# Sixteen batches of post-LN attention and a mixture of experts on one core: squares on ScalarE, constants moved out of VectorE, one DMA for the maxima, copies on VectorE, a new written-out order

## The diff under test

1. `a_sum` is split. A new step `a_sq` on ACT squares the unrotated projection straight from PSUM (activation Square with scale 8 to the power -0.5) into `sq1`, which has nine columns per head, the ninth preset to the constant; `a_red` on DVE sums nine columns, and `a_pow` waits for that alone. `a_rope` now waits for `a_sq` too, and `a_add` adds the two parts of the rotation. The squares (L1243) and L1249 are gone.
2. L1339, L1340 and L1412 are gone from DVE. POOL adds the constants itself, in one instruction ahead of `c_pow` and one ahead of `f_pow`; the factor (1 + EPS) goes into `gain2`, computed once.
3. `d_m` issues one DMA for all 16 rows; the waits count 16 instead of 64.
4. The second copies of both stacks are made by DVE: three copies in `a_stack`, two in `d_stack`.
5. `g_row` waits for the last two batches of its plan instead of for the last two scatters ahead of it.
6. `ORDER` is replaced as a whole: 3143 steps become 2741. Of `w_fill` 297 are left of 731, in 61 groups, the largest of 28 (ahead of `a_qT` of batch 0 and ahead of `d_xT` of batch 0).

| `w_fill` in the order | before | after |
|---|---|---|
| ahead of `a_xT` of batch 0, from there to `a_qkv` of batch 0 | 6, 2 | 22, 8 |
| ahead of `d_mT` of batch 0 | 143 | 180 |
| from there to `d_mT` of batch 15 | 503 | 94 |
| behind it | 85 | 23 |

`p_parts` moves from the middle of batch 2's scores, ahead of `d_kTc` and `d_qTc` of batch 0, to the middle of batch 0's scores, and `a_pow` of batch 2 comes directly behind the sums, well ahead of `c_mo` of batch 0.

```diff
@@ constants
-              slotrow=SLOTS, half=HA)
+              slotrow=SLOTS, half=HA, more=2 * T)
+        more=rows([EPS] * T + [EPS * EPS / (1.0 + EPS)] * T),
@@ SP
             def d_m(n):
                 sp.wait_ge(n_s.sem, n_s.upto(n, "mT"))
-                for i in range(4):
-                    sp.dma_start(qs2[32 * i + 24:32 * i + 25, n % 2, :, :], mT2[4 * i:4 * i + 4, n % 2, :]
-                                 ).then_inc(m_in[n % 2], 16)
+                sp.dma_start(qs2[24:P:32, n % 2, :, :], mT2[:, n % 2, :]
+                             ).then_inc(m_in[n % 2], 16)
...
-                for n in scattered[s][-2:]:
+                for n in (PLANS[k][0] - 1, PLANS[k][0]):
                     wait_turn(sp, rows_out[n % 2], n, 2, 16 * T)
@@ ACT
+            def a_sq(n):
+                act.wait_ge(a_t.sem, a_t.upto(n, "qkv"))
+                wait(act, a_m, n - 1, "sum")
+                nc.scalar.activation(sq1[:, :, :, 0:HD], bank("a_qkv", n)[:].rearrange("p (t h e) -> p t h e", t=T, e=HD)[:, :, 0:HT, :],
+                                     ACT.Square, scale=float(HD) ** -0.5).then_inc(a_q.sem, 1)
...
+                    nc.scalar.activation(gain2[:], ln_cols[:, 0:1], ACT.Identity, scale=(1.0 + EPS) ** -0.5
+                                         ).then_inc(gain_s.sem, 1)
@@ DVE
             def a_rope(n):
-                dve.wait_ge(a_t.sem, a_t.upto(n, "qkv"))
+                dve.wait_ge(a_q.sem, a_q.upto(n, "sq"))
...
-            def a_sum(n):
+            def a_add(n):
                 dve.wait_ge(a_v.sem, a_v.upto(n, "in"))
                 nc.vector.tensor_tensor(rot1[:], rot1[:], sw1[:], ALU.add).then_inc(a_v.sem, 1)
-                dve.wait_ge(a_v.sem, a_v.upto(n, "rot"))
-                nc.vector.tensor_tensor(sw1[:], rot1[:], rot1[:], ALU.mult).then_inc(a_v.sem, 1)
-                dve.wait_ge(a_v.sem, a_v.upto(n, "sq"))
-                nc.vector.tensor_reduce(ss1[:], sw1[:].rearrange("p t (h e) -> p (t h) e", e=HD), X, ALU.add
-                                        ).then_inc(a_v.sem, 1)
-                dve.wait_ge(a_v.sem, a_v.upto(n, "sum"))
+
+            def a_red(n):
+                dve.wait_ge(a_q.sem, a_q.upto(n, "sq"))
                 wait(dve, a_p, n - 1, "rms")
-                nc.vector.tensor_scalar(ms1[:], ss1[:], 1.0 / HD, EPS, ALU.mult, ALU.add).then_inc(a_v.sem, 1)
+                nc.vector.tensor_reduce(ss1[:], sq1[:].rearrange("p t h e -> p (t h) e"), X, ALU.add
+                                        ).then_inc(a_m.sem, 1)
...
+            def a_stack(n):
+                dve.wait_ge(a_v.sem, a_v.upto(n, "lo"))
+                s4 = stack1[:].rearrange("p (t h) (a e) -> p t h a e", t=T, e=HD)
+                nc.vector.tensor_copy(s4[:, :, 0:NH, 1:3, :], s4[:, :, 0:NH, 0::3, :])
+                nc.vector.tensor_copy(s4[:, :, NH:, 1, :], s4[:, :, NH:, 3, :])
+                nc.vector.tensor_copy(s4[:, :, NH:, 2, :], s4[:, :, NH:, 0, :]).then_inc(a_v.sem, 1)
...
-                nc.vector.tensor_scalar(ve1[:, 0, :], mv1[:, n % 2, :, 1], EPS, None, ALU.add).then_inc(c_v.sem, 1)
-                nc.vector.tensor_scalar(ve1[:, 1, :], mv1[:, n % 2, :, 1], 1.0 + EPS, EPS * EPS, ALU.mult, ALU.add
-                                        ).then_inc(c_v.sem, 1)
...
+            def d_stack(n):
+                dve.wait_ge(d_v.sem, d_v.upto(n, "lo"))
+                nc.vector.tensor_copy(stack2[:, 0:HQ, HD:2 * HD], stack2[:, 0:HQ, 0:HD])
+                nc.vector.tensor_copy(stack2[:, HQ:, 2 * HD:3 * HD], stack2[:, HQ:, 0:HD]).then_inc(d_v.sem, 1)
...
-                nc.vector.tensor_scalar(ve3[:], mv3[:, :, 1], EPS, None, ALU.add).then_inc(f_v.sem, 1)
@@ POOL
             def a_pow(n):
-                pool.wait_ge(a_v.sem, a_v.upto(n, "ms"))
+                pool.wait_ge(a_m.sem, a_m.upto(n, "sum"))
                 wait(pool, a_v, n - 1, "qn")
-                nc.gpsimd.tensor_tensor(rs1[:], ms1[:], half, ALU.pow).then_inc(a_p.sem, 1)
+                nc.gpsimd.tensor_tensor(rs1[:], ss1[:], half, ALU.pow).then_inc(a_p.sem, 1)
...
             def c_pow(n):
-                pool.wait_ge(c_v.sem, c_v.upto(n, "ve1"))
+                pool.wait_ge(c_v.sem, c_v.upto(n, "mv"))
+                nc.gpsimd.tensor_tensor(ve1[:], mv1[:, n % 2, :, 1].rearrange("p (a t) -> p a t", a=1).broadcast_to([P, 2, T]),
+                                        const["more"].rearrange("p (k t) -> p k t", t=T), ALU.add).then_inc(c_p.sem, 1)
...
             def f_pow(n):
-                pool.wait_ge(f_v.sem, f_v.upto(n, "ve"))
+                pool.wait_ge(f_v.sem, f_v.upto(n, "mv"))
+                nc.gpsimd.tensor_scalar(ve3[:], mv3[:, :, 1], EPS, None, ALU.add).then_inc(f_p.sem, 1)
```

More of the change, by code:

```diff
@@ L176 @@
[L176 to L187, removed]
-        45880),
@@ L327 @@
-    "d_nm": (6720, 9500, 12820, 15780, 19180, 22480, 24720, 28540, 31640, 35920, 39720, 43340, 45740, 49360, 51580,
-        54300),
-    "d_mT": (6820, 9700, 12980, 16220, 19360, 22560, 24960, 28700, 31800, 36040, 39960, 43480, 45960, 49500, 51780,
-        54460),
-    "d_mTc": (6880, 9880, 13040, 16380, 19460, 22600, 25160, 28760, 31920, 36080, 40060, 43620, 46000, 49520, 51840,
-        54900),
-    "d_m": (7000, 10220, 13480, 16720, 19480, 22960, 25560, 29000, 31960, 36500, 40320, 43740, 46360, 49700, 51960,
-        54980),
@@ L445 @@
-    "q_pad0": (53101,),
-    "q_pad1": (53102,),
-    "q_pad2": (53103,),
-    "q_pad3": (53104,),
-    "q_pad4": (53105,),
-    "q_pad5": (53106,),
-    "q_pad6": (53107,),
-    "q_pad7": (53108,),
+    "a_add": (76, 112, 189, 287, 418, 545, 679, 825, 945, 1069, 1212, 1366, 1509, 1623, 1806, 1929),
+    "a_kT": (110, 168, 259, 415, 512, 647, 751, 888, 1013, 1186, 1319, 1451, 1618, 1697, 1864, 2005),
+    "a_kTc": (111, 170, 262, 416, 525, 653, 758, 895, 1016, 1191, 1324, 1459, 1631, 1705, 1868, 2007),
@@ new lines @@
+    "a_load": (0, 35, 37, 38, 40, 209, 501, 577, 726, 922, 965, 1159, 1303, 1410, 1675, 1672),
+    "a_pow": (173, 275, 393, 531, 669, 803, 935, 1083, 1197, 1352, 1493, 1622, 1798, 1888),
+    "a_qT": (108, 162, 250, 369, 460, 610, 734, 879, 1002, 1169, 1307, 1431, 1601, 1693, 1862, 1967),
+    "a_qTc": (109, 165, 254, 372, 482, 617, 740, 884, 1007, 1171, 1311, 1433, 1604, 1702, 1870, 1973),
+    "a_qkv": (33, 74, 164, 263, 383, 508, 658, 786, 906, 1045, 1179, 1331, 1447, 1583, 1760, 1874),
+    "a_red": (39, 114, 171, 269, 389, 523, 667, 799, 917, 1079, 1194, 1347, 1461, 1617, 1777, 1884),
@@ new lines @@
+    "a_root": (41, 118),
+    "a_rope": (36, 79, 180, 280, 398, 529, 670, 806, 931, 1057, 1203, 1340, 1475, 1594, 1769, 1892),
+    "a_split": (77, 124, 211, 326, 428, 590, 711, 838, 976, 1151, 1230, 1420, 1579, 1660, 1834, 1936),
+    "a_sq": (34, 75, 167, 268, 386, 515, 663, 791, 910, 1053, 1189, 1334, 1454, 1588, 1766, 1881),
+    "a_stack": (78, 134, 219, 365, 454, 601, 725, 874, 991, 1162, 1302, 1428, 1590, 1671, 1844, 1961),
+    "a_xT": (23, 69, 115, 184, 319, 496, 565, 697, 823, 957, 1094, 1273, 1381, 1534, 1708, 1848),
@@ new lines @@
+    "c_ob": (185, 284, 402, 537, 684, 817, 932, 1077, 1216, 1371, 1497, 1587, 1739, 1912, 2091, 2206),
+    "c_pow": (212, 325, 430, 588, 737, 862, 974, 1124, 1281, 1422, 1556, 1689, 1790, 1980, 2136, 2243),
[4 rows of a table added]
+    "c_r": (205, 315, 423, 573, 722, 853, 963, 1108, 1261, 1407, 1538, 1669, 1775, 1960, 2120, 2230),
+    "c_sum": (181, 282, 395, 532, 671, 805, 925, 1056, 1202, 1368, 1474, 1582, 1733, 1893, 2085, 2193),
+    "c_x1": (312, 353, 516, 704, 749, 923, 1033, 1226, 1336, 1465, 1570, 1754, 1935, 2039, 2148, 2357),
@@ new lines @@
+    "d_kT": (286, 411, 539, 688, 811, 947, 1067, 1213, 1345, 1489, 1649, 1805, 1906, 2066, 2202, 2311),
+    "d_kTc": (290, 414, 542, 691, 814, 951, 1075, 1218, 1350, 1501, 1655, 1813, 1911, 2071, 2208, 2315),
+    "d_lo": (273, 396, 517, 660, 797, 921, 1046, 1188, 1328, 1463, 1627, 1764, 1880, 2045, 2190, 2297),
+    "d_m": (394, 498, 630, 781, 916, 1050, 1157, 1299, 1418, 1580, 1765, 1921, 2035, 2168, 2279, 2395),
+    "d_mT": (388, 493, 623, 776, 911, 1043, 1148, 1293, 1412, 1576, 1758, 1914, 2029, 2163, 2275, 2391),
@@ new lines @@
+    "g_out": (1840, 1926, 2015, 1989, 2117, 2246, 2180, 2262, 2256, 2350, 2401, 2374, 2448, 2441, 2518, 2490, 2509,
+        2530, 2545, 2557, 2569, 2578, 2605, 2595, 2612, 2626, 2636, 2647, 2658, 2667, 2678, 2689, 2700, 2708, 2719,
+        2725, 2735, 2738, 2740),
+    "g_row": (1503, 1514, 1596, 1533, 1664, 1603, 1778, 1653, 1648, 2127, 2114, 2104, 2108, 2132, 2332, 2118, 2359,
+        2450, 2467, 2457, 2453, 2474, 2511, 2542, 2550, 2555, 2563, 2581, 2559, 2594, 2606, 2611, 2621, 2634, 2646,
+        2656, 2669, 2681, 2693),
@@ new lines @@
+    "g_z": (1642, 1651, 1792, 1846, 1942, 2028, 2048, 2062, 2167, 2267, 2300, 2321, 2343, 2399, 2408, 2454, 2462,
+        2494, 2529, 2535, 2549, 2561, 2574, 2582, 2593, 2604, 2615, 2627, 2640, 2649, 2660, 2671, 2682, 2692, 2704,
+        2712, 2722, 2726, 2734),
+    "p_bT": (314,),
+    "p_bTc": (317,),
```

(34 more changed lines are left out.)

359 lines of the change are left out of this document (80 added, 279 removed), and 123 rows, old and new, of the table ORDER.

## The program it belongs to

```python
B, S, D = 16, 256, 128             # batches, tokens of one batch, width
q = rope(rms_norm(x @ w_q))        # 16 heads of 8; rms_norm(a) = a * rsqrt(mean(a*a) + 1e-5)
k = rope(rms_norm(x @ w_k))        # 4 heads of 8; v = x @ w_v, 4 heads
p = softmax(causal(50 * tanh(q @ k.T / sqrt(8) / 50)))
x = layernorm(x + (p @ v) @ w_o)
h = layernorm_gb(x)                # gain and bias
q2, k2, v2 = h @ wq + bq, h @ wk + bk, h @ wv + bv    # 16 heads of 8
x2 = x + softmax(q2 @ k2.T / sqrt(8)) @ v2 @ wo + bo  # no mask
e = argmax(layernorm_gb2(x2) @ gate_w + gate_b)       # one of 8 experts for each token
out = layernorm(x2 + relu(layernorm_gb2(x2) @ w1[e] + b1[e]) @ w2[e] + b2[e])
```

## Baseline

| | |
|---|---|
| Time, median of 3 runs | 636.28 us (631.78 to 637.45) |
| Span of the profiled execution, first to last instruction | 634.2 us |
| Median less span | 2.1 us |
| Busy: PE, DVE, ACT, POOL | 566.4, 490.1, 422.3, 417.1 us |
| Granted TensorE clock, mean over the span | 0.957 of full |
| Row maxima of batch 0 done / of batch 15 done (L1393) | 88.7 / 535.0 us |

### Its profile

The page is one execution under the profiler, slowest core; times in us unless marked ns, Lnnn a source line. Parts: engine busy times, 40 slices in busy tenths (PEclk is TensorE's granted clock), DMA queues, the critical chain, the costliest instruction groups (busy, mean ns, idle before and its releaser), DMA issues.

```text
span 634.2 us, 17034 instructions
## 1 busy us (share of the span) xinstructions
PE 566.4 (89%) x6112; PEld 352.5 (56%) x6112; DVE 490.1 (77%) x1360; ACT 422.3 (67%) x645; POOL 417.1 (66%) x441
## 2 busy tenths in 40 slices
PE   2697789999998999999999999999999999989891
PEld 2364344555454645555555665656656566578791
DVE  1735997798987897889889989999997978455542
ACT  1384717878796687587789598969777582645560
POOL 3357947576869678577786878879766062546664
PEclk9688899999998998999999999999999999899996
DMA  5500001000000000000103130000113219245640
GB/s 142 160 2 18 1 31 41 10 2 10 25 22 18 10 10 19 21 9 10 37 10 95 51 102 23 11 2 7 54 47 113 80 54 331 72 128 153 180 148 11
DMA packets 31731, 35.98 MB, mean 57 GB/s; under 512 B 6890, under 2 KB 23696, under 8 KB 31648
## 3 DMA queue, kind: packets, MB, share of 16 engines
q1 hardware_dynamic: 27712, 27.16, 14.8%
q0 software_dynamic: 2784, 6.43, 2.8%
q10 hardware_dynamic: 1152, 1.30, 0.7%
HBM read 21.97 MB, written 13.23 MB: 56 GB/s over the span
## 4 chain that ended last, share of the span: by engine, by line
PE 56%; DVE 18%; issue 7%; POOL 6%; ACT 6%; SPq 3%; DMA 3%; ACTq 0%; POOLq 0%; DVEq 0%
PE out L1033 8%; DVE mx L1386 7%; PE ring_p L857 7%; PE ring_s L1019 5%; PE ring_p L1099 5%; PE ring_s L999 4%; PE out L918 3%; PE ring_p L1087 3%; PE ring_s L905 2%; SPq L788 2%; PE ring_p L970 2%; PE ring_p L977 2%; DMA qs<-mT 2%; PE ring_s L1087 2%; PE out L931 2%
## 5 line engine op out<-in xcount | busy, mean ns | idle before, releaser
L1386 DVE TENSOR_REDUCE mx<-ring_s 128x4 f32<-128x1024 f32 x128 | 152.1, 1219 | 11.5 <-PE ring_s L999 9.9
L1160 ACT ACTIVATE p<-ring_s 128x1024 f32<-128x1024 f32 x128 | 125.2, 1028 | 28.2 <-PE ring_s L1019 27.6
L857 PE MATMUL ring_p<-blank 128*128 128x256 f16 x633 | 110.9, 284 | 14.9 <-DMA w_qkv<-in_L_attn_w_v 9.5
L1129 ACT ACTIVATE p<-ring_s 128x1024 f32<-128x1024 f32 x96 | 96.7, 1023 | 35.2 <-PE ring_s L905 33.6
L1590 POOL TENSOR_SCALAR stack<-stack 128x256 f16<-128x256 f16 (+1 forms) x96 | 65.6, 706 | 64.7 <-DVE stack L1378 33.2
L1587 POOL TENSOR_TENSOR rs<-ms,small 128x40 f32<-128x40 f32 x14 | 96.0, 6860 | 14.8 <-DVE ms L1249 14.4
L1606 POOL TENSOR_SCALAR_AFFINE_SELECT p<-p 128x512 f32<-128x512 f32 (+1 forms) x96 | 76.4, 805 | 36.8 <-ACT p L1133 36.1
L1133 ACT ACTIVATE p<-p 128x1024 f32<-128x1024 f32 x96 | 99.1, 1059 | 0.5
L857 PEld LDWEIGHTS ring_p<-blank 128*128 128x128 f16 x633 | 57.8, 102 | 49.5 <-issue 23.7
L1033 PE MATMUL out<-p,v 128*32 128x256 f32 x1024 | 69.1, 398 | 0.0
L999 PE MATMUL ring_s<-kc,qs 32*128 32x256 f16 x512 | 50.1, 278 | 9.0 <-DVE qs L1300 3.4
(11 more groups left out here) (169 smaller groups left out, 1084.3 us busy)
## 6 DMA issues: line engine op xcount, KB each, us to landing
w_up<-in_L_ffn_w SPq DMA_DIRECT2D x39, 256.0 KB, 2.7
...
qs<-mT SPq DMA_DIRECT2D x64, 2.0 KB
...
out<-t_y,t_idx POOLq DMA_INDIRECT x39, 2.8
...
```

Of the source, the lines that this page charges most:

```text
L857: nc.tensor.matmul(spare[:, 0:256], blank[:, 0:P], blank[:, 0:256], start=True, stop=True)
L1129: nc.scalar.activation(p1[:, u], bank(f"b_sc{u}", n)[:], ACT.Tanh, scale=float(ISQ / CAP)).then_inc(b_s.sem, 1)
L1160: nc.scalar.activation(p2[:, u], bank(f"e_sc{u}", n)[:], ACT.Exp, scale=float(ISQ)).then_inc(e_s.sem, 1)
L1386: nc.vector.tensor_reduce(mx2[:, t, 2 * pair:2 * pair + 2, 2 * k:2 * k + 2], bank(f"d_mx{j}", n)[:].rearrange("p (z g s) -> p z g s", z=2, ...
```

## Timing with the edit

Change in run time: -5.3%.

| | before | after |
|---|---|---|
| Time, median | 636.79 us | 599.94 us (598.47 to 604.26) |
| Ratio, 95% interval | | 0.9465 [0.9432, 0.9497] |
| Span of the profiled execution | 634.2 us | 596.7 us |
| Head / full batches / tail | 88.7 / 446.3 / 99.2 us | 79.9 / 425.4 / 91.4 us |

The change is 5.35% faster; 612 had been forecast. The median before counts a fourth run. The full batches run from the maxima of batch 0 to those of batch 15, as in the earlier trace rows.

The account below looks back on a forecast made before the run. No engine is full; the written-out order with its handovers sets the time. Head -9, full batches -23.4 and clock +8 give -24.4, span 609.8, plus 2.1: 612 us. Range 590 to 638; the forecast's own 598 to 625.

Parts of the forecast that it names:

- The sum itself: Whole kernel: head -9, full batches -23.4, clock +8, tail 0, together -24.4 us on the 634.2 us span.
- rival 3: Full batches: the new order's own waits eat the gain there; head -9, clock +8, 635 us; chance 0.11.
- Fillers: Full batches: 81% of fillers go, and with them up to 26.5 us of the 32.7 us they hold on the chain.
- Waits that come back: Full batches: of 35.4 us saved a third returns, 12 us, mostly PE waiting for the maxima; net -23.4 us.
- One DMA: Full batches: one issue for the maxima instead of what the chain counts as three saves 8.9 us.
- Copies and stacks in the full batches: DVE changes by +2.6 us in all (ends -3 and +18), counted as nothing; PE seldom waited for the stacks' transposes.
- Squares: ACT, full batches: about 0.45 us each, 7 us in all; delay of `a_rope` offset by removed DVE work, taken as even.
- The clock: Full batches: with fillers gone, five more falls to 1.2 GHz at 1.7 us each, +8 us; ends 0 and 42.
- Rival 2: Full batches: short PE idles drop the clock in every batch, 12 more falls, +42 us, 646 us; chance 0.13.
- The head: Up to batch 0's maxima: `a_pow` -3, `p_parts` -5.8, stacks -3, one DMA -1.2, more fillers +4; sum -9 us.
- The tail: After batch 15's maxima: fillers fall from 85 to 23, fixed series of expert slots; taken as 0, ends -3 and +3.
- Rival 4: DVE's `a_add` waits for the long power on POOL, up to +74 us less 24, 686 us; chance 0.04.

Follow-up runs that it names:

- The four corners: Old or new code in old or new order, ratios to the kernel before: old/old 1, new code/old order 1.024, old code/new order 1.107, both new 0.947.
- the thinned one: Kernel before, old order, with only 94 of 503 fillers kept between the first and last transpose of the maxima: ratio 1.0314, full batches 474.5 us.

## Looking back

### Why the prediction was right, and where it was not

The time lies in the range, 2% below the centre, and the class was right. The mechanism behind the number was not: that the sum came so near is in part luck, as terms far too large and far too small made it up. By its steps:

- **The sum itself** is the step that failed. I added prices of single edits, taken from the chain of the old list, and gave the order no term of its own except rival 3. The four corners above show that there is no such sum: each of the two parts, edits and order, costs time without the other. What the order changed is how much other work stands between a hand-over and its user. Shown for the DMA by the count of steps and the wait rows; for the stacks by the waits; for the rest of the list only argued.
- **Fillers, up to 26.5 us.** The view was read rightly, but it cannot say this. The chain ran through L857 for 7% of the stretch and 50 us of fillers less gave nothing at full clock, as far as the three intervals show: something else ended within the same time. In the new list the chain has them at 10.0% (L682, 46 us) and four fifths of the added time shows. A line's share of the chain bounds what its removal can give at the same clock; it gave none of it in one list and most of it in the other.
- **Waits that come back, 12 us.** Not seen. DVE's wait for the maxima's scores rose by only 3.6 us, and the full batches gained 20.9 us, 5.5 more than my net 15.4. The wait over the full batches, before and then after:

```profile
DVE mx L1386 <- PE ring_s L999: 9.9, 16, 1.9
```
```profile
DVE mx L1264 <- PE ring_s L859: 13.5, 18, 3.6
```

- **One DMA, 8.9 us.** 3.7 us alone (less than half the size), some 38 in the new list. I took it from the chain's 13.3 us; the waits of PE for this DMA, 2.3 us in the same trace, would have warned. The landing of all 16 rows took 1.82 us in the chain, near the 1.62 of the last of four, and not twice that.
- **Copies and stacks in the full batches, nothing.** The copies were sized well (1.38 us for 1.46). DVE's instructions, summed by form, fell from 533.4 to 532.1 us, where 2.6 more was taken with 3 less as the end; the page's busy time, which counts once what overlaps, fell by 8.7. Wrong was "PE seldom waited for them": true of the old list (0.2 us), 34 us of waits and 50 us of the stretch in the new.
- **Squares, even.** In the new list they are worth 5.2% of the time. In the old list they brought DVE a wait of 5.5 us for ACT; their share of the 2.4% there was not isolated.
- **The clock, 8 us.** Two further stretches instead of five, but longer ones: low 29 us against 14, by the quarter 4 us. The sign held, the size was half. Rival 2 is real in another place: thinning the old list cost 28 us of the profiled stretch by the clock. That short idles between groups of matmuls make the clock swing is what the page "TensorE: Matmul & The Clock Gate" of the Trainium skill says (section "A second HAM failure mode: psum-queue depth-cycling"); the trace agrees, with 0.87 over 474.5 us. PE's idle time alone does not tell the two lists apart: 43 us of 474.5 in the thinned one at 0.87, 34 us of 425 in the new one at 0.97.
- **The head, 9 us.** 8.8 measured. `p_parts` as priced. The stacks (18 us when undone, 3 foreseen) and the squares (15, 3 foreseen) were far too small, and again do not add: the right total came from parts that overlap.
- **The tail, nothing.** 7.8 us less; most of it the order's.
- **Rival 4** falls. Eleven of the sixteen sums of the rotation lie wholly inside a power, and ten of these took 0.48 us, one 0.56. Timelines of DVE and POOL, batch 6's:

```profile
149.34 0.48 DVE L1112 TENSOR_TENSOR rot<-rot,sw 128x320 f32<-128x320 f32 x1
```
```profile
147.10 6.76 POOL L1463 TENSOR_TENSOR rs<-ss,small 128x40 f32<-128x40 f32 x1 [2.50 <-DVE ss L1117]
```

Both operands of L1112 lie in SBUF and it takes 0.48 us, its shortest. The rule of the Trainium skill weighed in the forecast (page "SBUF — State Buffer", section "Who interferes with whom") would have held it to the power's end at 153.9 us; the measurement decides against it for this pair.

Of what was to show each step: DVE is at 89%, not over 90; batches 3 to 8 took 26.4 us on average (21.0 to 30.6) where 27 to 28 had been said; the fillers hold 0.7% of the chain of the full batches and 1.5% of the whole one, not 3; four stretches at half clock lie behind 100 us, not five to eight. The head, the single issue and the add beside the power came as written, the landing within 0.2 us.
